# Batch 1 of the attention stage projected before the first maxima, with four score banks in turn for these and constants, weights and row zeroing issued later

## The chip, the cores and the metric

One Trainium2 chip, one of its cores. The metric is device time of one execution in microseconds (us): of the kernel before, the median of three runs. A profiled execution of the same kernel gives the rows below. The engines are TensorE (PE in the rows, PEld for its weight loads), VectorE (DVE), ScalarE (ACT), GpSimd (POOL) and SyncE (SP), whose queue issues nearly all transfers.

## The reference

The input x has 8 batches of 512 tokens with 128 features. Four layers are added to it, each on the layer-normed value:

- causal softmax attention with rotary embedding, 16 heads of width 8;
- a mixture of experts: 64 experts of hidden width 512, each token goes to its 3 best, at most 64 tokens an expert, in token order over the whole input;
- linear attention without softmax, scores divided by an exponential of a projection;
- the same mixture of experts again.

```
x = x + attn_a(layernorm(x)); x = x + ffn(layernorm(x))
x = x + attn_b(layernorm(x)); x = x + ffn(layernorm(x))
```

The change concerns the beginning of the first layer, and where some transfers for the later layers are issued.

## The kernel before

The engines run programs written by hand, which meet only at semaphores. The first layer is a pipeline over batches: in iteration `it`, batch a = it is normalised and projected (stage 0), batch b = it - 1 gets the row maxima of its scores (stage 1), batch c = it - 2 its scores, exponentials and products with v (stage 2), and batch d = it - 3 its output projection, residual and routing (stage 3). There are iterations 0 to 10, the first four written out. Each engine has its `a_body` for one iteration (lines 571, 798, 921, 1199 and 1475 for SP, GpSimd, ScalarE, VectorE and TensorE), and inside it a loop over 40 units `u`, one score bank of 512 columns each. `A_ORDER` (line 97) says at which unit TensorE does which extra step of which stage: the transposes `xt` at unit 4, the projections `q`, `qr`, `k`, `kr` at 6, 8, 12, 15 (`qr` and `kr` are the rotated halves), `v` at 17, the turning of the second-half maxima `mt1` at 2 and of the first-half ones `mt0` at 23. The steps take turns on PSUM banks 6 and 7, and `claim` waits for the reader of the step before on that bank.

**Maxima.** In stage 1, TensorE computes query-major scores into a bank and VectorE reduces it to four columns (line 1181). In iteration 1 nothing else runs beside it, and TensorE computes two heads' banks together (`both_halves`); VectorE waits for both of the pair. Three banks (PSUM 2 to 4) are used in turn, so the second bank of a pair waits for the reduction of the first bank of the pair before. After 20 reductions `join_maxima` combines a half (lines 1192 to 1197), `mt0` or `mt1` turns it, ScalarE copies it out (line 960), and SP writes it as rows into the query stack (`maxima_rows`, line 568). Iteration 2 may begin once all 40 reductions are done, the stacks of batch 1 have landed and the first-half maxima rows of batch 0 too.

**Operands.** q and k are multiplied by the rotary tables on VectorE (line 1214), split into three bf16 parts on GpSimd (`split`, lines 730 to 739, five instructions of 128x512 for q and five for k), written to memory by SP (`write_parts`, line 549, three transfers each) and read back as stacks `qstk` and `kstk`, whose row order differs (`load_stacks`, line 556, four transfers for each half of the heads). In iteration 0 the split of k is done by VectorE (lines 1099 to 1103).

**Layer norm of the first layer.** The statistics of batch 0's four tiles come at the start; those of the other 28 tiles after batch 0's projections (`first_statistics`, lines 1067 to 1072). GpSimd raises the variances to -1/2 (lines 671 and 694), VectorE multiplies out the factors (line 1077), ScalarE normalises batch 1 (line 897).

**GpSimd's constants.** Behind the power of the 28 columns, in iteration 0, GpSimd fills `vext` and the routing constants (`routing_constants`, from line 700).

**SP's queue.** Its order is: inputs; zeros for the two buckets (line 507); two of the nine row zeroings (line 511, 768 KB each, from a zeroed piece of `probs`); parts of batch 0; its first-half stacks. In iteration 1: second-half stacks; all constants of the later layers (24 transfers, lines 491 to 501); seven row zeroings; parts of batch 1; first-half maxima rows of batch 0; first-half stacks of batch 1. In iteration 2: second-half stacks of batch 1, second-half maxima rows, eight transfers of the first experts' weights (512 KB each, lines 521 and 522), then the parts of batch 2 and what follows. ScalarE, whose exponentials write into `probs`, waits at the start of iteration 2 for all zeroings.

Of the kernel before, what the change touches and what calls it, by code (L numbers as in the profile page):

```python
# [34 lines left out]
P = 128  # L35
# [25 lines left out]
EARLY_ROWS = 2  # L61
# [25 lines left out]
def key_place(h, i):  # L87

    for k, bank_ in enumerate(KEY_BANKS):
        for hh, ii, at, cols in bank_:  # L90
# [7 lines left out]
           ("wo", 13, 3), ("kr", 15, 0), ("v", 17, 0), ("xt2", 21, 3), ("mt0", 23, 1), ("lg", 26, 3), ("pos", 33, 3))  # L98
C_ORDER = (("ctx", 0, 3), ("n", 1, 1), ("wo", 2, 3), ("q", 3, 1), ("k", 4, 1), ("kt", 6, 1), ("vt", 7, 1),
# [86 lines left out]

def step_before(order, it, on, name):
# [12 lines left out]
def max_bank(k):  # L200


    return k % MAX_RING, MAX_RING if k >= MAX_RING else k + BANKS - max(m for m in range(BANKS) if m % MAX_RING == k)
# [27 lines left out]
def build(nc, x, Wq, Wk, Wv, Wo, Wqk, bqk, bWv, bv, Wn, bn, bWo, bo, gate_w, gate_b, w1, b1, w2, b2,  # L231
          cosT, sinT, out):
    ctx = ExitStack()
    with ctx:
# [146 lines left out]
        MX = bank[:, 2:5, :]  # L381
# [76 lines left out]
        ONES_READY, VAR1_READY, VAR1_REST_READY = 2, 3, 4  # L458
        CLEARED_READY = 2
        LN1_READY, SPLIT_EARLY, LN1_REST_READY = 1, 2, 3  # L460
# [17 lines left out]
        def _(sp):  # L478
# [30 lines left out]
            def zero_rows(b):  # L509

                sp.dma_start(y_d.rearrange("(b p r) d -> b p (r d)", p=P, r=TB * K)[b], cleared[:, 0:TB * K * D]) \
                    .then_inc(rows_zeroed, 16)
# [58 lines left out]
            def a_body(it, par, on):  # L571
# [4 lines left out]
                if static(it, 1):  # L576
                    load_constants()
                    for n in range(EARLY_ROWS, B + 1):
                        zero_rows(n)
                if on[2]:  # L580
                    maxima_rows(c, par, 1)
                if static(it, 2):
                    prefetch_weights(eb)
                if on[0]:
                    write_parts(sa, a, par, 0)
                    write_parts(sa, a, par, 1)
                if on[1]:
# [3 lines left out]
                if on[0]:  # L591
# [3 lines left out]
                    load_stacks(sa, par, 0)  # L595

# [34 lines left out]
            for n in range(EARLY_ROWS):  # L631
                zero_rows(n)
# [20 lines left out]
        def _(pool):  # L653
# [37 lines left out]
            def rest_of_power():  # L691

                pool.wait_ge(var1_ready, VAR1_REST_READY)
                nc.gpsimd.tensor_tensor(rstd1[:, TB:NT], var1[:, TB:NT], minus_half[:, TB:NT], ALU.pow) \
                    .then_inc(pow1_ready, 1)

            def routing_constants():

                for t in vext:
                    nc.gpsimd.memset(t[:, :, :, :], 1.0)  # L700
# [97 lines left out]
            def a_body(it, par, on):  # L798
# [15 lines left out]
                if static(it, 0):  # L814
                    pool.wait_ge(ln1_ready, SPLIT_EARLY)
                    fence().then_inc(sa["split_ready"], 1)
                    rest_of_power()
                    routing_constants()
                elif on[0]:
                    split(1, sa, a)  # L820
                if static(it, 3):
# [51 lines left out]
        def _(act):  # L873
# [47 lines left out]
            def a_body(it, par, on):  # L921
                a, b, c, d = it, it - 1, it - 2, it - 3
                steps = {u: (name, stage) for name, u, stage in A_ORDER}
# [825 lines left out]
```

## Time and profile before

| | |
|---|---|
| runs | median 1054.39 us, 1053.39 to 1056.63 (3 runs) |
| profiled execution | 1060.32 us, its span 1058.6 us |
| granted TensorE clock, mean | 0.843 |
| busy over the span | PE 751.6 us (71%), DVE 668.5 (63%), POOL 472.4 (45%), ACT 441.7 (42%) |
| PE busy by 40ths of the span, tenths, first ten | 3 3 5 8 8 9 8 8 8 8 |
| clock, same | 9 5 5 7 9 9 8 9 8 9 |

A slice is 26.5 us. The first three slices have the emptiest TensorE of the attention stage and its lowest clock. "Busy" of an engine is the time in which an instruction of it was under way; the clock is the share of 2.4 GHz that TensorE was granted.

### The profile page before, as it was taken

The page shows a single profiled execution, that of the slowest core. Times are in us where ns is not written, and L with a number is a line of the kernel's source. Part 1 is how long each engine was busy: PE and PEld are TensorE (multiplying, and loading weights), DVE is VectorE, ACT ScalarE, POOL GpSimd, SP SyncE. Part 2 cuts the span into 40 slices and gives each one's busy share as a digit, 9 for nine tenths or more (in the row PEclk, how much of TensorE's full clock was granted, in tenths as well). Part 3 has the DMA queues.
Part 4 walks back from the last instruction along what each step waited for, and adds up shares of the span by engine and source line. Part 5 has one row for each costly group of instructions (what it writes and reads, how often), then busy time and mean ns, then how long its engine had stood idle before and what let it go on. Part 6 is the DMA issues. An engine that isn't in the chain of part 4 may idle for free.

```text
span 1058.6 us, 24149 instructions
## 1 busy us (share of the span) xinstructions
PE 751.6 (71%) x8244; PEld 436.5 (41%) x8244; DVE 668.5 (63%) x1774; ACT 441.7 (42%) x906; POOL 472.4 (45%) x668
## 2 busy tenths in 40 slices
PE   3358898888789888940988827887788751688760
PEld 1123444444344444420545514665565631354440
DVE  5476889889688998333332334899998762232227
ACT  1004865656466666720433423443333211243326
POOL 6442250838183752355232320146666666333334
PEclk9557998989898898965999967999988875799985
DMA  8688422323131310050699743111110032399937
GB/s 325 147 277 229 110 67 57 107 45 108 37 98 37 99 38 4 3 182 5 208 348 343 259 159 129 32 47 55 45 39 7 6 108 78 112 345 346 315 98 271
DMA packets 112111, 140.91 MB, mean 133 GB/s; under 512 B 20569, under 2 KB 72764, under 8 KB 111760
## 3 DMA queue, kind: packets, MB, share of 16 engines
q1 hardware_dynamic: 103824, 131.50, 39.2%
q0 software_dynamic: 8192, 8.15, 2.6%
q8 instruction: 58, 0.95, 0.4%
q14 instruction: 37, 0.30, 0.1%
HBM read 105.13 MB, written 43.25 MB: 140 GB/s over the span
## 4 chain that ended last, share of the span: by engine, by line
PE 30%; DVE 24%; issue 21%; POOL 10%; DMA 8%; ACT 5%; SPq 1%; DVEq 1%; POOLq 0%; ACTq 0%
PE bank L1451 7%; DVE bmax L1181 5%; PE bank L1495 5%; PE bank L1409 4%; DMA expert_out<-probs,out_row 4%; POOL expert_out L793 3%; PE bank L1413 3%; POOL bucket L774 3%; DVE xres L1298 3%; PE bank L1659 2%; ACT xn L897 2%; DVE qstk L1312 2%; PE bank L1464 2%; PE bank L1609 2%; PE bank L1404 1%
## 5 line engine op out<-in xcount | busy, mean ns | idle before, releaser
L933 ACT ACTIVATE probs<-bank 128x512 f32<-128x512 f32 x320 | 181.2, 594 | 137.3 <-PE bank L1451 135.8
L774 POOL DMA_INDIRECT bucket<-xn,slot_u x192 | 193.6, 1008 | 62.3 <-issue 62.3
L1181 DVE TENSOR_REDUCE bmax<-bank 128x4 f32<-128x512 f32 x320 | 202.5, 678 | 23.2 <-PE bank L1451 21.9
L1451 PE MATMUL bank<-qstk,kstk 50*128 50x128 bf16 (+3 forms) x512 | 127.6, 320 | 45.9 <-DVE bmax L1181 27.6
L1451 PE MATMUL bank<-kstk,qstk 48*128 48x512 bf16 (+3 forms) x512 | 125.1, 337 | 36.7 <-DMA kstk<-parts_k 19.8
L744 POOL TENSOR_TENSOR pool_scratch<-minus_half 128x1 bf16<-128x1 f32 x98 | 19.3, 197 | 230.6 <-DVE probs L1279 121.0
L1451 PEld LDWEIGHTS bank<-qstk,kstk 50*128 50x128 bf16 x512 | 36.8, 97 | 142.3 <-DVE bmax L1181 59.0
L1495 PE MATMUL bank<-probs,vext 128*32 128x512 f32 (+3 forms) x1024 | 94.3, 470 | 0.2
L993 ACT ACTIVATE probs<-probs 128x512 f32<-128x512 f32 x64 | 40.3, 630 | 103.9 <-DVE probs L1270 98.7
L793 POOL DMA_INDIRECT expert_out<-probs,out_row x64 | 63.4, 991 | 35.8 <-POOL pool_scratch L744 20.3
L1279 DVE TENSOR_TENSOR probs<-bank,probs 128x128 f32<-128x128 f32 x64 | 18.6, 290 | 95.2 <-DMA expert_out<-probs,out_row 90.9
L1270 DVE TENSOR_TENSOR probs<-bank,b_s 128x512 f32<-128x512 f32 x64 | 44.3, 692 | 53.4 <-PE bank L1617 47.9
L1602 PE MATMUL bank<-ident,xb_s 128*128 128x128 f32 x64 | 21.8, 348 | 67.5 <-DMA xb_s<-bucket 45.8
L1451 PE MATMUL bank<-mask_k,near_k 64*128 64x128 bf16 (+1 forms) x320 | 69.3, 216 | 0.0
L1451 PE MATMUL bank<-mask_k,far_k 64*128 64x128 bf16 (+1 forms) x320 | 67.8, 212 | 0.0
L1451 PE MATMUL bank<-mask_q,near_q 64*128 64x128 bf16 (+1 forms) x320 | 67.2, 226 | 0.0
L897 ACT ACTIVATE xn<-xres,smean,spow 128x128 f32<-128x128 f32 (+1 forms) x96 | 39.5, 486 | 66.3 <-POOL smean L753 66.3
L1451 PE MATMUL bank<-mask_q,far_q 64*128 64x128 bf16 (+1 forms) x320 | 65.8, 221 | 0.0
L1404 PE MATMUL bank<-ident,xn 128*128 128x128 f32 x128 | 24.6, 324 | 54.4 <-ACT xn L897 54.1
L889 ACT ACTIVATE o_s<-bank 128x512 f32<-128x512 f32 x64 | 38.0, 593 | 50.0 <-PE bank L1644 43.0
L1617 PEld LDWEIGHTS bank<-ident,probs 128*128 128x128 f32 x256 | 36.1, 209 | 52.9 <-issue 51.2
L730 POOL TENSOR_TENSOR parts_qs<-rope_q 128x512 bf16<-128x512 f32 x8 | 10.2, 1274 | 101.3 <-DVE rope_q L1214 101.2
(219 smaller groups left out, 1846.8 us busy)
## 6 DMA issues: line engine op xcount, KB each, us to landing
w_own<-L_ffn_w SPq DMA_DIRECT2D x64, 512.0 KB, 5.6
qstk<-L_ffn_w SPq DMA_DIRECT2D x32, 512.0 KB, 5.4
kstk<-L_ffn_w SPq DMA_DIRECT2D x32, 512.0 KB, 5.6
yrows<-expert_out SPq DMA_DIRECT2D x13, 768.0 KB, 4.6
expert_out<-probs SPq DMA_DIRECT2D x9, 768.0 KB, 9.1
qstk<-parts_q SPq DMA_DIRECT2D x32, 192.0 KB
kstk<-parts_k SPq DMA_DIRECT2D x32, 192.0 KB
bucket<-probs SPq DMA_DIRECT2D x2, 2112.0 KB, 13.8
```

The costliest lines, as they stand in the source:

```text
L774: nc.gpsimd.indirect_dma_start(bucket[:, :], bass.IndirectOffsetOnAxis(ap=slot_u[dp][:, j:j + 1], axis=0), xn2[dp][:, j // K, :], None, bo ...
L793: nc.gpsimd.indirect_dma_start(y_d[:, :], bass.IndirectOffsetOnAxis(ap=out_row[:, at:at + 1], axis=0), y_s[:, 1 - par, :], None, bounds_ch ...
L889: nc.scalar.activation(o_s[:, g, :], O, ACT.Copy).then_inc(s["o_copied"], 1)
L897: last = nc.scalar.activation(dst[:, t, 0:D], flat(xres[:, bass.ds(tile0 + t, 1), :]), ACT.Identity, scale=factor(t), bias=offset(t))
L933: nc.scalar.activation(probs[:, j, :], SC[:, u % 2, :], ACT.Exp, scale=SCALE) \
L993: nc.scalar.activation(hact[:, par, :, :, :], hpre[:, par, :, :, :], ACT.Gelu) \
L1181: nc.vector.tensor_reduce(bmax[:, at:at + 4], tiles(MX[:, max_bank(k)[0], :]), AX.X, ALU.max) \
L1270: tt(hpre[:, par, :, :, :].rearrange("p a c n -> p (a c) n"), bank[:, 6 + par, :].rearrange("p (a n) -> p a n", n=CAP), b1_s[:, bass.ds(q ...
L1409: mm(dst, w, xnT[:, :], start=True, stop=True).then_inc(s["proj_full"], 1)
L1451: return mm(*operands[n], start=(n == 0), stop=(n == len(operands) - 1), skip_group_check=True)
L1495: last = mm(O[32 * j:32 * j + 32, P * i:S], vext[par][:, i, QG * g + j, :], probs[:, k, at:at + S - P * i], start=(i == 0), stop=(i == 2), ...
L1617: last = nc.tensor.transpose(bank[:, 6 + par, :].rearrange("p (t c n) -> p t c n", t=2, c=HC)[:, :, c, :], hrow[:, par, c:HID:HC], ident[: ...
```

## The change

- In iteration 1, `xt`, `q`, `qr`, `k` and `kr` of batch 1 are placed at units -5 to -1, in front of the first maxima, and `v` at unit 1.
- In iteration 1 the maxima use four banks in turn (PSUM 2, 3, 0, 1), which makes a pair wait only for the pair before the last. In the other iterations the ring is of three banks, as before.
- The statistics and factors of the 28 tiles are made in two steps: batch 1's four, then the other 24; GpSimd's power for the 24 comes after its splits in iteration 1, and VectorE waits for it at unit 10 of iteration 1. ScalarE asks for these factors at the start of iteration 2.
- GpSimd fills one `vext` in iteration 0 and the other, with the zeros in `yrows` and the routing constants, at the end of iteration 1.
- SP: in iteration 1, the parts of batch 1 follow the second-half stacks of batch 0, then the first-half stacks of batch 1, the first-half maxima rows, and last the constants. The weights go to the end of iteration 2. All nine row zeroings go to the end of iteration 3, from `yrows`.

The diff, with the unchanged lines around it cut:

```diff
@@ -58,7 +58,6 @@
 OUT_OF_RANGE = 8192.0
-EARLY_ROWS = 2
@@ -96,6 +95,7 @@
            ("wo", 13, 3), ("kr", 15, 0), ("v", 17, 0), ("xt2", 21, 3), ("mt0", 23, 1), ("lg", 26, 3), ("pos", 33, 3))
+A_FIRST = {"xt": -5, "q": -4, "qr": -3, "k": -2, "kr": -1, "v": 1}
 C_ORDER = (("ctx", 0, 3), ("n", 1, 1), ("wo", 2, 3), ("q", 3, 1), ("k", 4, 1), ("kt", 6, 1), ("vt", 7, 1),
@@ -184,6 +184,17 @@
+def a_steps(it):
+    first = A_FIRST if static(it, 1) else {}
+    return {first.get(name, u): (name, stage) for name, u, stage in A_ORDER}
+def a_units(it):
+    return range(-5 if static(it, 1) else 0, BANKS)
 def step_before(order, it, on, name):
@@ -197,10 +208,12 @@
-def max_bank(k):
-    return k % MAX_RING, MAX_RING if k >= MAX_RING else k + BANKS - max(m for m in range(BANKS) if m % MAX_RING == k)
+def max_bank(it, k):
+    if static(it, 1):
+        return (2, 3, 0, 1)[k % 4], 4
+    return 2 + k % MAX_RING, MAX_RING if k >= MAX_RING else k + BANKS - max(m for m in range(BANKS) if m % MAX_RING == k)
@@ -378,7 +391,6 @@
         SC = bank[:, 0:4, :]
-        MX = bank[:, 2:5, :]
         ST = bank[:, 4, 0:(TB - 1) * P]
@@ -455,9 +467,9 @@
         IDENT_READY, MASKS_READY, ROUTING_READY = 1, 3, 4
-        ONES_READY, VAR1_READY, VAR1_REST_READY = 2, 3, 4
+        ONES_READY, VAR1_READY, VAR1_SECOND_READY, VAR1_REST_READY = 2, 3, 4, 5
         CLEARED_READY = 2
-        LN1_READY, SPLIT_EARLY, LN1_REST_READY = 1, 2, 3
+        LN1_READY, SPLIT_EARLY, LN1_SECOND_READY, LN1_REST_READY = 1, 2, 3, 4
         WEIGHTS_READY, LATE_READY = 1, 3
@@ -508,7 +520,7 @@
-                sp.dma_start(y_d.rearrange("(b p r) d -> b p (r d)", p=P, r=TB * K)[b], cleared[:, 0:TB * K * D]) \
+                sp.dma_start(y_d.rearrange("(b p r) d -> b p (r d)", p=P, r=TB * K)[b], flat(yrows[0])) \
                     .then_inc(rows_zeroed, 16)
@@ -573,17 +585,17 @@
                     load_stacks(sa, 1 - par, 1)
-                if static(it, 1):
-                    load_constants()
-                    for n in range(EARLY_ROWS, B + 1):
-                        zero_rows(n)
                 if on[2]:
                     maxima_rows(c, par, 1)
-                if static(it, 2):
-                    prefetch_weights(eb)
                 if on[0]:
...
                     write_parts(sa, a, par, 1)
+                if static(it, 1):
+                    sp.wait_ge(sa["parts_written"], (a + 1) * 2 * PART_DMAS * 16)
+                    load_stacks(sa, par, 0)
+                    maxima_rows(b, 1 - par, 0)
+                    load_constants()
+                    return
                 if on[1]:
@@ -593,6 +605,12 @@
                     load_stacks(sa, par, 0)
+                if static(it, 2):
+                    prefetch_weights(eb)
+                if static(it, 3):
+                    sp.wait_ge(consts_ready, ROUTING_READY)
+                    for n in range(B + 1):
+                        zero_rows(n)
@@ -628,8 +646,6 @@
             zero_buckets()
-            for n in range(EARLY_ROWS):
-                zero_rows(n)
             expert_phase(eb, lambda: over_batches(sp, 4, a_body), (sa["score_full"], B * BANKS),
@@ -688,16 +704,16 @@
-            def rest_of_power():
-                pool.wait_ge(var1_ready, VAR1_REST_READY)
-                nc.gpsimd.tensor_tensor(rstd1[:, TB:NT], var1[:, TB:NT], minus_half[:, TB:NT], ALU.pow) \
+            def more_power(t0, t1, ready):
+                pool.wait_ge(var1_ready, ready)
+                nc.gpsimd.tensor_tensor(rstd1[:, t0:t1], var1[:, t0:t1], minus_half[:, t0:t1], ALU.pow) \
                     .then_inc(pow1_ready, 1)
...
-                for t in vext:
-                    nc.gpsimd.memset(t[:, :, :, :], 1.0)
+                nc.gpsimd.memset(vext[1][:, :, :, :], 1.0)
+                nc.gpsimd.memset(yrows[0][:, :, :], 0.0)
                 nc.gpsimd.memset(sel_o[:, :], 0.0)
@@ -814,10 +830,13 @@
                     fence().then_inc(sa["split_ready"], 1)
-                    rest_of_power()
-                    routing_constants()
+                    more_power(TB, 2 * TB, VAR1_SECOND_READY)
+                    link(nc.gpsimd.memset(vext[0][:, :, :, :], 1.0))
                 elif on[0]:
                     split(1, sa, a)
+                if static(it, 1):
+                    more_power(2 * TB, NT, VAR1_REST_READY)
+                    routing_constants()
                 if static(it, 3):
@@ -920,8 +939,8 @@
                 a, b, c, d = it, it - 1, it - 2, it - 3
-                steps = {u: (name, stage) for name, u, stage in A_ORDER}
-                for u in range(BANKS):
+                steps = a_steps(it)
+                for u in a_units(it):
                     g, j = divmod(u, GROUP_BANKS)
@@ -929,15 +948,16 @@
                             act.wait_ge(bucket_zeroed, BUCKET_ZERO_DMAS * 16)
-                            act.wait_ge(rows_zeroed, (B + 1) * 16)
                         nc.scalar.activation(probs[:, j, :], SC[:, u % 2, :], ACT.Exp, scale=SCALE) \
...
                                      (sa["out_full"], c))
-                    if u == 0 and static(it, 1):
+                    if u == 0 and static(it, 2):
                         act.wait_ge(ln1_ready, LN1_REST_READY)
-                    if u == 0 and on[0]:
+                    if u == a_units(it)[0] and static(it, 1):
+                        act.wait_ge(ln1_ready, LN1_SECOND_READY)
+                    if u == a_units(it)[0] and on[0]:
                         wait(act, sa["xt_full"], a)
@@ -1178,7 +1198,7 @@
                 dve.wait_ge(sa["max_full"], b * BANKS + k + 1 + pair)
-                nc.vector.tensor_reduce(bmax[:, at:at + 4], tiles(MX[:, max_bank(k)[0], :]), AX.X, ALU.max) \
+                nc.vector.tensor_reduce(bmax[:, at:at + 4], tiles(bank[:, max_bank(it, k)[0], :]), AX.X, ALU.max) \
                     .then_inc(sa["max_done"], 1)
@@ -1198,8 +1218,8 @@
                 a, b, c, d = it, it - 1, it - 2, it - 3
-                rope_slots = [u for name, u, _ in A_ORDER if name in ("q", "qr", "k", "kr")]
-                for u in range(BANKS):
+                rope_slots = [u for u, (name, _) in a_steps(it).items() if name in ("q", "qr", "k", "kr")]
+                for u in a_units(it):
                     if u == 0 and on[2]:
@@ -1217,8 +1237,11 @@
                         dve.wait_ge(x_rest_dma, 16)
-                        first_statistics(TB, NT)
-                        first_factors(TB, NT, 2)
+                        first_statistics(TB, 2 * TB)
+                        first_factors(TB, 2 * TB, 2)
+                        first_statistics(2 * TB, NT)
+                    if u == 10 and static(it, 1):
+                        first_factors(2 * TB, NT, 3)
                     if u == 0 and static(it, 3):
@@ -1241,7 +1264,7 @@
                         find_slots(ra, 0, d, 1 - par)
-                    if on[1]:
+                    if on[1] and u >= 0:
                         maxima(it, b, u)
@@ -1474,7 +1497,7 @@
                 a, b, c, d = it, it - 1, it - 2, it - 3
-                steps = {u: (name, stage) for name, u, stage in A_ORDER}
+                steps = a_steps(it)
                 if static(it, 1):
@@ -1500,14 +1523,14 @@
                     group, k = max_unit(it, u)
-                    return score_operands(MX[:, max_bank(u)[0], :], qstk[1 - par], kstk[1 - par],
+                    return score_operands(bank[:, max_bank(it, u)[0], :], qstk[1 - par], kstk[1 - par],
                                           QG * group + 2 * (k // 5), QUERY_BANKS[k % 5], KR, True)
...
                     for v in (u, u + 1):
-                        wait(pe, sa["max_done"], b * BANKS + v - max_bank(v)[1] + 1)
+                        wait(pe, sa["max_done"], b * BANKS + v - max_bank(it, v)[1] + 1)
                     first, second = query_operands(u), query_operands(u + 1)
@@ -1518,14 +1541,14 @@
-                for u in range(BANKS):
+                for u in a_units(it):
                     g, j = divmod(u, GROUP_BANKS)
...
                         keys_ = score_operands(SC[:, u % 2, :], kstk[par], qstk[par], QG * g, KEY_BANKS[j], KM, False)
-                    if on[1]:
+                    if on[1] and u >= 0:
                         if u in (0, BANKS // 2):
@@ -1533,7 +1556,7 @@
                             queries_ = query_operands(u)
-                            wait(pe, sa["max_done"], b * BANKS + u - max_bank(u)[1] + 1)
+                            wait(pe, sa["max_done"], b * BANKS + u - max_bank(it, u)[1] + 1)
                     if on[2]:
```

## Rows read from the trace of the kernel before

**Rows 1.** Busy time by stretch: core 0, us, busy time (instructions) per engine, clock, DMA share, GB/s

```profile
39.81:84.65 44.84, 25.92 (x169) 12.21 (x170) 30.30 (x55) 1.78 (x3) 17.75 (x32) 0.54 0.77 207
84.65:123.45 38.80, 35.84 (x424) 18.24 (x428) 28.51 (x51) 26.16 (x50) 11.89 (x10) 0.88 0.61 185
171.12:219.59 48.47, 41.34 (x498) 21.21 (x502) 43.07 (x104) 30.29 (x60) 27.48 (x33) 0.93 0.31 83
84.65:94.10 9.45, 8.57 (x66) 4.26 (x67) 4.26 (x8) 5.94 (x13) 0.00 (x0) 0.50 0.53 87
```

**Rows 2.** Chain that ended last, 45 to 85 us: start, us, what

```profile
45.59 2.06 PE bank L1409 x2
...
79.39 5.16 DMA kstk<-parts_k
84.65 0.70 PE bank L1451 x5
```

**Rows 3.** Timeline, 5 to 12 us: start, us, engine, line, operation, count, [idle before]

```profile
5.12 0.81 DVE L1067 BATCH_NORM_STATS2 bn<-xres 128x6 f32<-128x128 f32 x4
...
6.62 1.04 POOL L671 TENSOR_TENSOR rstd<-var,minus_half 128x4 f32<-128x4 f32 x1 [0.39 <-DVE var L1072]
...
7.99 1.65 ACT L897 ACTIVATE xn<-xres,mean,rstd 128x128 f32<-128x128 f32 x4 [0.72 <-DVE mean L1077]
...
9.78 1.08 PE L1404 MATMUL bank<-ident,xn 128*128 128x128 f32 x4 [3.27 <-ACT xn L897]
...
10.90 0.60 ACT L883 ACTIVATE xnT<-bank 128x512 f32<-128x512 f32 x1 [1.27 <-PE bank L1404]
```

**Rows 4.** Timeline, 25 to 38 us, VectorE and GpSimd

```profile
25.05 5.50 DVE L1067 BATCH_NORM_STATS2 bn<-xres 128x6 f32<-128x128 f32 x28
...
30.59 1.95 DVE L1070 BATCH_NORM_AGGREGATE stat<-bn 128x2 f32<-128x6 f32 x28
...
32.84 4.81 POOL L694 TENSOR_TENSOR rstd<-var,minus_half 128x28 f32<-128x28 f32 x1 [7.43 <-DVE var L1072]
37.60 3.55 POOL L700 MEMSET vext<- 128x2048 f32 x2
```

**Rows 5.** Timeline, 62 to 69 us, VectorE and GpSimd, split of batch 1's keys

```profile
62.07 0.69 DVE L1214 TENSOR_TENSOR rope_k<-bank,cossin 128x512 f32<-128x512 f32 x1 [1.31 <-PE bank L1409]
...
62.90 1.28 POOL L730 TENSOR_TENSOR parts_ks<-rope_k 128x512 bf16<-128x512 f32 x1 [4.03 <-DVE rope_k L1214]
...
67.82 1.15 POOL L739 TENSOR_TENSOR parts_ks<-rope_k,parts_ks 128x512 bf16<-128x512 f32 x1
```

**Rows 6.** Timeline, reductions of maxima banks beside TensorE, in two iterations

```profile
71.00 1.29 DVE L1181 TENSOR_REDUCE bmax<-bank 128x4 f32<-128x512 f32 x2 [0.31 <-PE bank L1451]
...
71.84 0.61 PE L1451 MATMUL bank<-kstk,qstk 48*128 48x384 bf16 x4 [0.88 <-DVE bmax L1181]
...
72.70 1.29 DVE L1181 TENSOR_REDUCE bmax<-bank 128x4 f32<-128x512 f32 x2 [0.41 <-PE bank L1451]
...
117.20 3.84 DVE L1181 TENSOR_REDUCE bmax<-bank 128x4 f32<-128x512 f32 x6 [0.60 <-PE bank L1451]
```

**Rows 7.** Timeline, VectorE, ends of the two joins of maxima

```profile
66.74 1.05 DVE L1197 TENSOR_TENSOR msplit<-negm,msplit 128x32 bf16<-128x32 f32 x1
...
84.04 0.42 DVE L1192 TENSOR_REDUCE negm<-bmax 128x8 f32<-128x32 f32 x4
...
84.71 0.19 DVE L1197 TENSOR_TENSOR msplit<-negm,msplit 128x32 bf16<-128x32 f32 x1
```

**Rows 8.** Timeline of SP's queue, 37 to 64 us: the constants' first and the zeroings

```profile
37.26 0.44 SPq L491 DMA_DIRECT2D wq_s<-L_attn_b_Wqk  x1
...
51.08 12.73 SPq L511 DMA_DIRECT2D expert_out<-probs  x7
```

**Rows 9.** Timeline, a turning of first-half maxima, and SP's last stack load of iteration 3

```profile
111.19 0.39 PE L1471 MATMUL bank<-ident_b,msplit 128*16 128x128 bf16 x4
...
157.96 0.93 SPq L556 DMA_DIRECT2D kstk<-parts_k  x2
```


## The prediction

> **What bounds the kernel now.** I read the mean load of the stretches first, then the chain of waits, then the timeline of each engine in the first 90 us. The attention stage is a pipeline of iterations, each of which moves one batch one stage further. The stretches show where it is thin [rows 1]. Iteration 1 lasts from 39.81 to 84.65 us and holds 25.9 us of TensorE, 30.3 us of VectorE and 1.8 us of ScalarE in 44.8 us; its clock is 0.54, that is, nearly all of it at 1.2 of the two levels 1.2 and 2.4 GHz. Iteration 2 has 35.8 us of TensorE in 38.8 us. So in iteration 1 no engine is full: TensorE and VectorE hand each other work in turn. Two chains close it within 0.6 us of each other. One is the maxima: the last of 40 bank reductions ends at 84.0, just in front of the join at 84.04 [rows 7]. The other is the operands of batch 1: four projections between the maxima, GpSimd's split, the write to memory and the load of the stacks, which lands at 84.55 [rows 2]. The chain of waits names the second, but removing it alone would be worth 0.6 us. The change touches both.
>
> **The ring of four banks.** Before, a pair of banks waits until the first of the pair before it is reduced, so the two engines alternate: a pair every 1.70 us (71.00 to 72.70), of which VectorE works 1.29 and then waits 0.41 for TensorE [rows 6]. With four banks TensorE fills one pair while VectorE empties the other. TensorE needs about 0.9 us a pair even at 1.2 GHz, less than 1.29, so VectorE sets the pace. What it does when fed is seen in iteration 2: six reductions in 3.84 us, 0.64 us each [rows 6]. The price of a fed reduction is thus between 0.64 and 0.85 (half of 1.70); I take 0.64, since with four banks VectorE is fed as those six were.
>
> **Batch 1 in front.** Its start needs its own four tiles' factors. They begin where VectorE now starts on all 28 tiles, at 25.05 [rows 4]. For batch 0 the same steps are seen: from the start of the statistics it is 2.87 us to the normalisation, 4.66 to the transposes and 6.38 to the end of the evacuation [rows 3]. So GpSimd's small power ends near 27.7 and xnT stands at 31.4. VectorE meanwhile does the other 24 tiles: 24/28 of (5.50 + 1.95) and 0.2 for the variance, 6.6 us, from 27.9 to 34.5 [rows 4]. A projection at 1.2 GHz takes 2.06 us [rows 2]: q and qr are done at 35.6, their rotary products on VectorE (0.69 each [rows 5]) at 36.3. k and kr share a bank and alternate with VectorE: 36.35 + 2.06 + 0.7 + 2.06 + 0.7 gives 41.9. TensorE is free for the first maxima at 41.2 instead of 39.81; the v projection follows the first pair.
>
> **The wait that the change adds.** VectorE now stops ahead of bank 10 until GpSimd has raised the other 24 variances, and GpSimd does that only after both splits of batch 1. GpSimd: the q split can start 0.14 us after the rotary product, 36.45, and lasts from 62.90 to 68.97 in the rows, 6.07 us [rows 5]; it ends at 42.5. The k split finds its operand ready at 41.9 and ends at 48.6. The power over 28 columns took 4.81 us, over 4 columns 1.04 [rows 3, 4]: 0.157 us a column, so 4.18 for 24, end at 52.9. VectorE by then has done ten banks: first pair near 42.0 to 43.3, the v projection and the second pair of TensorE until 44.4, four fed pairs until 49.5. It waits some 3.5 us; behind it stand reductions 10 to 39, TensorE (its four banks full), and the start of iteration 2. VectorE goes on at 53.1. So the start of the maxima does not matter here within 3.5 us; GpSimd's chain does.
>
> **The sum.** 53.1 + 30 x 0.64 = 72.3. One join of 20 maxima lies in between: 0.86 us undisturbed (84.04 to 84.90), 1.7 where GpSimd's split ran beside it, its last instruction 1.05 instead of 0.19 [rows 7]. It falls near 59.5 and GpSimd is then at memsets and selects, so I take 0.86: 73.2, and 0.1 to the first matmul of iteration 2: **73.3 instead of 84.65, a gain of 11.3 us**. The row on the subtract of the join is the case for a rule of the Trainium skill, "SBUF — State Buffer", section "Who interferes with whom": a VectorE instruction with two SBUF inputs contends with a GpSimd instruction that reads SBUF, and not with one that only writes. The trace agrees: 1.05 us beside the split and 0.19 alone [rows 7]. By that rule a join that met a split again would make the sum 0.9 us more.
>
> **Do the other inputs of iteration 2 come in time?** The k parts leave at 48.6; three issues, the write, four issues and the load took from 69.0 to 84.55, 15.6 us, with a queue full of zeroings ahead of them [rows 2, 5, 8]. Even at that price the first-half stacks of batch 1 land at 64.2. The first-half maxima rows follow the join at 60.4 and some 1.3 us of turning and evacuation: landed by about 67. Both are before 73.3. Then SP issues the constants: 13.8 us for all of them (37.26 to 51.08 [rows 8]), until about 78. The second-half stacks of batch 1 are behind them and land near 85. They are wanted at unit 20 of iteration 2; the turning at unit 23 came 26.5 us after that iteration's start [rows 9], so the want is near 73.3 + 23 = 96, with 11 us in hand. If that cover were gone, every us would be lost in full.
>
> **Zeroings and weights.** Seven row zeroings took 12.73 us of SP's queue, 1.82 each [rows 8]; nine take 16.4. In iteration 3 they follow its last stack load, issued to 158.9 [rows 9], then to 147.6, so SP is free at 164. Iteration 4 starts at 171.12 [rows 1], then 159.8: its second-half stacks are issued 4 us late and land by some 175, wanted about 25 us after its start, 185. Cost nothing, 10 us in hand. The weights' eight transfers go behind the stack load of iteration 2 and have the same cover in iteration 3. ScalarE's wait on the zeroings goes away; they had been issued by 63.8 [rows 8], so nothing is gained. GpSimd's new memset lies behind the power: two memsets of 2048 columns took 3.55 us [rows 4], this one has 1536, and GpSimd's next needed work is in iteration 2. All cost 0.
>
> Everything after iteration 2's start moves by the same amount, since it waits for work and not for a date. The profiled execution took 1060.32 us (span 1058.6), 5.9 above the median of 1054.39; it would give 1049.0 (span 1047.3). Against the median: 1054.39 - 11.3 = **1043.1 us**. About 0.3% (3 us) is what a measurement of this kernel can tell from no change.
>
> **Rivals.**
> 1. *The clock rises earlier* (0.12). Iteration 2's first 9.45 us run at 1.2 GHz with 8.57 us of TensorE and 5.94 us of ScalarE [rows 1]. TensorE will be denser in the fed loop (0.9 of 1.29 us instead of 0.9 of 1.70), and if it comes in at 2.4 GHz, ScalarE bounds those 9.45 us: up to 3.5 us more, 1039.6. Against it: in the present loop the level stayed low. The Trainium skill, "TensorE: Matmul & The Clock Gate", section "A second HAM failure mode: psum-queue depth-cycling", says that cycling through PSUM banks with micro-idles makes the clock swing between both levels; in this trace the loop of iteration 1 stays at the lower level nearly throughout, clock 0.54 [rows 1].
> 2. *The ring does not do what it says* (0.08): something else keeps the pair at 1.70 us, 15 x (1.70 - 1.28) = 6.3 us back: 1049.4. Against it: the waits of both engines name only each other [rows 6].
> 3. *Part comes back in iterations 2 to 4* (0.10): the constants or the weights hold a stack load for some us beyond its cover; 2 to 8 us of gain left, 1046 to 1052; a fifth of this case within 0.3%.
> 4. *Slower: the zeroings in iteration 3* (0.05). Nine transfers behind which the second-half stacks of batch 3 stand. It decides once SP is over 10 us later than worked out, and loses the whole gain at 21. At 4.6 us a zeroing instead of 1.82, 25 us more, the time would be 1054.4 + 4 = 1058. Against it: the measured 1.82 was in the same queue.
> 5. *Same* (0.03): the gain of iteration 1 is real and all waited away in iteration 2: 1054.
>
> Forecast 0.62. The range takes in rivals 1 and 2 and most of 3: 1039.5 to 1049.5. Faster 0.90 (forecast, 1, 2, four fifths of 3), same 0.05, slower 0.05.
>
> **What would show it.** Right: first matmul of iteration 2 at 73.3, one wait of VectorE of 3 to 4 us ahead of its eleventh reduction with GpSimd's power as its releaser, reductions 0.64 us apart behind it, first matmul of the maxima near 41.2, row zeroings near 148 to 164 with no wait for stacks on TensorE behind them, all of the difference before 74 us. Wrong: reductions still in pairs with gaps of 0.4; TensorE waiting for a DMA at unit 20 of iterations 2 to 4; iteration 2 longer than 38.8 us.

## The result and the profile after

The changed kernel takes 1043.86 us (median of 20 runs), beside 1055.19 for the kernel before on the same chip (20 runs). The comparison leaves disturbed runs out and gives a ratio of 0.990, 95% interval 0.9885 to 0.9915: 9.0 to 12.1 us faster. A second comparison gave 0.9877 (0.9845 to 0.9909). The forecast was 1043.1, a gain of 11.3.

First the page of the profile of the changed kernel: the span, the busy times, and TensorE with its clock in 40 slices.

```profile
span 1037.0 us, 24154 instructions
...
PE 748.5 (72%) x8244; PEld 435.7 (42%) x8244; DVE 667.1 (64%) x1776; ACT 441.5 (43%) x906; POOL 473.8 (46%) x670
...
PE   3469989897988888821988927888888751698860
...
PEclk9659999898889898955999968998888875799985
```

The busy times are those of before within half a per cent; only idle time went. The two profiled spans differ by 21.6 us, twice the gain of the medians, so they have to be compared in parts. Up to the start of iteration 2 the difference is 13.3 us: it starts at 71.32 instead of 84.65. From there to the first weights that are loaded into the query stacks, at the end of the attention stage, it takes 366.4 us after and 367.9 before. From there to the end it is 599.3 us after and 606.0 before; but a second profile of the changed kernel has 606.3 there and one of the kernel before 603.3. So these last 6.7 us are variation between executions, in phases that the change doesn't touch.

The same stretches as in [rows 1] (columns as there), iteration 1, iteration 2, and the first 9.45 us of iteration 2:

```profile
38.75:71.32 32.57, 15.48 (x158) 8.85 (x157) 25.82 (x50) 1.18 (x2) 20.08 (x30) 0.60 0.29 83
71.32:109.54 38.22, 35.24 (x424) 18.01 (x428) 29.09 (x55) 26.28 (x51) 11.89 (x10) 0.90 0.51 111
...
71.32:80.77 9.45, 8.56 (x67) 4.21 (x67) 4.72 (x12) 6.47 (x13) 0.00 (x0) 0.58 0.27 30
```

Iteration 1 went from 44.84 us to 32.57, its VectorE from 68% busy to 79%. Iteration 2 has kept its length, 38.2 us to 38.8, and its first 9.45 us are for the most part at the lower level of the clock still (0.58, and 0.53 in a second profile; before 0.50).

The timeline of the changed kernel, all engines, from the normalisation of batch 1 to the first matmul of iteration 2:

```profile
27.59 1.65 ACT L916 ACTIVATE xn<-xres,mean,rstd 128x128 f32<-128x128 f32 x4 [7.33 <-DVE mean L1097]
...
31.25 3.75 PE L1432 MATMUL bank<-xnT,wT 128*128 128x512 f32 x4 [0.78 <-ACT xnT L902]
...
35.04 0.69 DVE L1234 TENSOR_TENSOR rope_q<-bank,cossin 128x512 f32<-128x512 f32 x1 [0.30 <-PE bank L1432]
...
35.88 1.27 POOL L746 TENSOR_TENSOR parts_qs<-rope_q 128x512 bf16<-128x512 f32 x1 [5.93 <-DVE rope_q L1234]
...
37.69 1.13 PE L1432 MATMUL bank<-xnT,wT 128*128 128x512 f32 x2 [0.78 <-DVE rope_k L1234]
38.75 0.39 PE L1474 MATMUL bank<-kstk,qstk 48*128 48x512 bf16 x2
...
39.47 6.20 DVE L1201 TENSOR_REDUCE bmax<-bank 128x4 f32<-128x512 f32 x10
...
46.80 1.15 POOL L755 TENSOR_TENSOR parts_ks<-rope_k,parts_ks 128x512 bf16<-128x512 f32 x1
47.91 4.17 POOL L710 TENSOR_TENSOR rstd<-var,minus_half 128x24 f32<-128x24 f32 x1
...
52.12 0.18 DVE L1097 SCALAR_TENSOR_TENSOR mean<-stat,rstd 128x24 f32<-128x24 f32 x1 [6.46 <-POOL rstd L710]
52.22 6.06 DVE L1201 TENSOR_REDUCE bmax<-bank 128x4 f32<-128x512 f32 x10
58.32 0.42 DVE L1212 TENSOR_REDUCE negm<-bmax 128x8 f32<-128x32 f32 x4
...
59.14 12.04 DVE L1201 TENSOR_REDUCE bmax<-bank 128x4 f32<-128x512 f32 x20
...
71.32 0.58 PE L1474 MATMUL bank<-qstk,kstk 50*128 50x512 bf16 x1 [1.57 <-DVE bmax L1201]
```

Read it from the end. Iteration 2 waits for VectorE, which reduces 20 banks in 12.04 us, a bank each 0.60 us, without a gap; before that the join, and ten more in 6.06. Ahead of these stands the wait, 6.46 us with GpSimd's power as its releaser. That power began the moment the second split ended (46.80 + 1.15), and the first split began right behind the second rotary product (35.04 + 0.69).

SP's queue of the changed kernel: parts of batch 1, its first-half stacks, the first constant, the second-half stacks, the nine zeroings of iteration 3 and the first stack load of iteration 4:

```profile
41.97 1.58 SPq L561 DMA_DIRECT2D parts_q<-parts_qs  x3
47.98 1.33 SPq L561 DMA_DIRECT2D parts_k<-parts_ks  x3
51.38 0.81 SPq L568 DMA_DIRECT2D qstk<-parts_q  x2
...
63.29 0.44 SPq L503 DMA_DIRECT2D wq_s<-L_attn_b_Wqk  x1
...
77.64 6.60 SPq L568 DMA_DIRECT2D qstk<-parts_q  x2
...
146.41 9.29 SPq L523 DMA_DIRECT2D expert_out<-yrows  x9
158.67 1.62 SPq L568 DMA_DIRECT2D qstk<-parts_q  x2
```

The parts leave as soon as they are split; before, they stood behind the zeroings until 63.8 [rows 8]. No engine waits for a transfer in iterations 1 to 4.

### The profile page after: what moved, and what is told of

Same layout as the page of the kernel before. It is cut to its first block, busy times and chain, and to the rows that moved or that the text cites. A ratio compares the mean times of both kernels' runs of the same rounds, so it can differ in the third digit from the quotient of the medians.

```text
span 1037.0 us, 24154 instructions
## 1 busy us (share of the span) xinstructions
PE 748.5 (72%) x8244; PEld 435.7 (42%) x8244; DVE 667.1 (64%) x1776; ACT 441.5 (43%) x906; POOL 473.8 (46%) x670
## 4 chain that ended last, share of the span: by engine, by line
PE 31%; DVE 25%; issue 21%; POOL 10%; DMA 6%; ACT 5%; DVEq 1%; POOLq 0%; SPq 0%; ACTq 0%
PE bank L1474 8%; DVE bmax L1201 6%; PE bank L1518 5%; PE bank L1432 4%; DMA expert_out<-probs,out_row 4%; POOL expert_out L809 3%; PE bank L1436 3%; POOL bucket L790 3%; DVE xres L1321 3%; ACT xn L916 2%; PE bank L1682 2%; DVE qstk L1335 2%; PE bank L1487 2%; DVE st L1135 1%; PE bank L1427 1%
## 5 line engine op out<-in xcount | busy, mean ns | idle before, releaser
L760 POOL TENSOR_TENSOR pool_scratch<-minus_half 128x1 bf16<-128x1 f32 x98 | 19.2, 196 | 225.2 <-DVE probs L1302 116.5
L1625 PE MATMUL bank<-ident,xb_s 128*128 128x128 f32 x64 | 21.4, 341 | 64.4 <-DMA xb_s<-bucket 45.7
## 6 DMA issues: line engine op xcount, KB each, us to landing
bucket<-probs SPq DMA_DIRECT2D x2, 2112.0 KB, 13.3
```

## The experiments

Where nothing else is said, the measure is the start of iteration 2, the first matmul from `qstk` to `kstk`: 84.65 before (84.36 in the second profile of that kernel, the run `e0_before_again`), 71.32 after.

> The kernel before, unchanged, to see how much the start of iteration 2 varies between executions: 84.65 in the first profile. Expected 83 to 85; if it is 82 or less, the gain of the change at that point is smaller than the 13.3 us that the two first profiles show.

It was 84.36, in an execution of 1053.97 us.

**The ring alone.**

```diff
-    return k % MAX_RING, ...
+    if static(it, 1):
+        return (2, 3, 0, 1)[k % 4], 4
+    return 2 + k % MAX_RING, ...
```

> The kernel before with one edit: four maxima banks in iteration 1 (PSUM 2, 3, 0, 1). My theory: two chains closed iteration 1 together, so the ring alone is worth little. VectorE should end its 40 reductions near 72 to 75 us, and the first matmul of iteration 2 stays near 82 to 84.6, waiting for the stacks of batch 1, whose parts SP cannot write before its zeroings are issued (63.8). Ratio to before 0.997 to 1.0. Rival, the alternation of TensorE and VectorE was the bound and the ring is the gain: iteration 2 starts near 76 and the ratio is 0.992 or less.

Ratio 0.9973 (0.9948 to 0.9998). From the timeline, VectorE's second twenty reductions and TensorE's first matmul of iteration 2:

```profile
59.60 12.04 DVE L1182 TENSOR_REDUCE bmax<-bank 128x4 f32<-128x512 f32 x20
...
82.72 0.58 PE L1452 MATMUL bank<-qstk,kstk 50*128 50x512 bf16 x1 [12.50 <-DMA kstk<-parts_k]
```

The ring did what it should, 0.60 us a reduction without a gap. But VectorE had then been done for 10 us, and TensorE waited 12.50 us for the stacks. The ring alone gave 1.6 to 1.9 us at iteration 2 (beside 84.36 and 84.65); the rival falls.

**The change without the ring.**

```diff
     if static(it, 1):
-        return (2, 3, 0, 1)[k % 4], 4
+        return 2 + k % 3, 3
```

> The changed kernel with the ring of iteration 1 back at three banks. My theory: the ten reductions ahead of GpSimd's power still fit (39.5 + 5 x 1.65 = 47.8, before 52.1), the 30 behind it cost 15 x 1.65 = 24.8 instead of 18: first matmul of iteration 2 at 77.5 to 78.5 instead of 71.3, 6 to 7 us over the changed kernel (some 1050), ratio to before near 0.996. Rival, the gain came from the earlier projections and the queue alone: iteration 2 starts at 73 or earlier.

Iteration 2 started at 77.71, the ratio was 0.9965 (0.9932 to 0.9999). So the ring is worth 6.4 us on top of the rest, where it was worth 1.6 to 1.9 alone, and the rest without the ring gives 6.7 to 6.9.

**The old order of SP's queue.** Left out of the cut below: two zeroings in front of iteration 0, the old source of the zeros, and ScalarE's wait for all zeroings are back too.

```diff
                     load_stacks(sa, 1 - par, 1)
+                if static(it, 1):
+                    load_constants()
+                    for n in range(2, B + 1):
+                        zero_rows(n)
...
                     maxima_rows(b, 1 - par, 0)
-                    load_constants()
                     return
...
-                if static(it, 3):
-                    sp.wait_ge(consts_ready, ROUTING_READY)
-                    for n in range(B + 1):
-                        zero_rows(n)
```

> The changed kernel with SP's order of before for constants and row zeroings: two zeroings in front, then in iteration 1 the constants and seven zeroings ahead of the parts of batch 1, from the zeroed piece of probs, with ScalarE's wait at iteration 2. Projections in front, four banks and both steps of statistics stay. My theory: the parts of batch 1 are split by 48 but leave only behind the zeroings, near 64 to 71, and the stacks land at 81 to 84; the first matmul of iteration 2 is there instead of at 71.3, and the run is 10 to 12 us over the changed kernel, ratio to before 0.996 to 1.0. Rival, the order of the queue hides and ring and early projections carry the gain: iteration 2 starts at 71 to 75.

Iteration 2 started at 83.22, and TensorE had then waited 12.90 us for a transfer. No ratio was formed for it; its profiled execution took 1056.04 us, no less than the kernel before (median 1055.46 on the same chip). Its chain, from SP's last zeroing on (SPq L561 are the parts, L580 the maxima rows):

```profile
63.29 1.24 SPq L523
64.57 1.26 SPq L561
...
71.15 5.17 DMA parts_k<-parts_ks
80.20 2.98 DMA qstk<-mbuf
```

With ring and projections as in the change, the queue's order is worth 11.9 us. The ring shortens the chain of maxima, the queue's order that of the operands, and iteration 2 waits for the later of the two: what shortens the maxima gave next to nothing without the new order (1.6 to 1.9 the ring alone, 1.1 to 1.4 ring and early projections together), while the new order with the early projections and without the ring gave 6.7 to 6.9. The new order by itself wasn't run.

**The projections at their old units.**

```diff
-A_FIRST = {"xt": -5, "q": -4, "qr": -3, "k": -2, "kr": -1, "v": 1}
+A_FIRST = {}
...
-    return range(-5 if static(it, 1) else 0, BANKS)
+    return range(0, BANKS)
...
-                    if u == 10 and static(it, 1):
+                    if u == BANKS - 1 and static(it, 1):
```

> The changed kernel with batch 1's transposes and projections at their old units 4 to 17 between the maxima (VectorE's factors of the 24 tiles then at unit 39, since GpSimd's power would otherwise wait for a product behind it). My theory, after the run with the factors at unit 20: the place of the projections is worth little once queue and ring are as in the changed kernel, because the maxima then begin at 34 to 36, when the stacks land, and the projections fill TensorE's idle time: first matmul of iteration 2 at 65 to 69. Rival, the projections in front are what shortens iteration 1: it starts at 74 or later.

Iteration 2 started at 68.83, 2.5 us before the changed kernel; ratio to before 0.9889 (0.9835 to 0.9942). This edit does two things at once, as it also moves VectorE's wait from unit 10 to unit 39, where the power has long been done. So 68.83 doesn't say what the early projections are worth. For that the runs further down are needed, which keep them early and have no wait at unit 10 either. They start iteration 2 at 68.04; and once the join's cast is out of the way of GpSimd's memsets at 64.97 with the k projections at 2.4 GHz, at 67.97 and 68.70 with these at 1.2. Early projections are thus worth between 0.1 and 3.9 us. The timeline of the run with the old units, VectorE and GpSimd, shows what holds it:

```profile
41.91 0.69 DVE L1234 TENSOR_TENSOR rope_q<-bank,cossin 128x512 f32<-128x512 f32 x1 [2.38 <-PE bank L1432]
...
54.31 1.16 POOL L753 TENSOR_TENSOR parts_ks<-rope_k,parts_ks 128x512 bf16<-128x512 f32 x1
...
55.08 0.43 DVE L1216 CAST msplit<-negm 128x32 bf16<-128x32 f32 x1
...
55.54 1.08 DVE L1217 TENSOR_TENSOR msplit<-negm,msplit 128x32 bf16<-128x32 f32 x1
```

Its first reduction began at 35.85, 3.6 us earlier than in the changed kernel, but VectorE then waited 4.0 us in all for projections (2.38 of them here), and its join fell beside the split of the keys, where it took 1.9 us instead of 0.8. The expectation, 65 to 69, was met; its reason, that the place of the projections is worth little, doesn't hold beside the 64.97.

**The wait at unit 10.**

```diff
-                    if u == 10 and static(it, 1):
+                    if u == BANKS // 2 and static(it, 1):
                         first_factors(2 * TB, NT, 3)
```

> The changed kernel with VectorE's wait for GpSimd's power of the 24 variances moved from unit 10 to unit 20 of iteration 1, behind the join. In the changed kernel this wait held VectorE for 6.5 us (45.7 to 52.1). My theory: nothing else is late by then, so reductions run through, power is done at 52.1 when VectorE gets there near 52.7, and the first matmul of iteration 2 comes at 64.5 to 65.5 instead of 71.3; some 6 us under the changed kernel (1037 to 1038), ratio to before near 0.984. Rival, the stacks or maxima rows take over: TensorE waits for a DMA at the start of iteration 2 and most of the 6 us is lost.

Ratio 0.9841 (0.9805 to 0.9877). The wait was gone, but iteration 2 started at 68.04, 3.3 us earlier and not 6. No transfer was waited for, so the rival isn't the reason. The timeline of VectorE and GpSimd:

```profile
51.98 0.42 DVE L1212 TENSOR_REDUCE negm<-bmax 128x8 f32<-128x32 f32 x4
...
52.34 1.79 POOL L715 MEMSET vext<- 128x2048 f32 x1
...
52.44 3.18 DVE L1216 CAST msplit<-negm 128x32 bf16<-128x32 f32 x1
...
54.08 1.37 POOL L716 MEMSET yrows<- 128x1536 f32 x1
...
55.46 0.12 POOL L718 MEMSET sel_d<- 128x32 f32 x1
...
55.65 0.19 DVE L1217 TENSOR_TENSOR msplit<-negm,msplit 128x32 bf16<-128x32 f32 x1
```

The cast of 32 columns, 0.18 us in the join of the changed kernel, took 3.18, and ended at 55.62, 0.17 us after the second of the two large memsets and 0.04 after the second of two small ones behind them. Moving the wait had moved the join under GpSimd's memsets. The first attempt to show that:

```diff
-                nc.gpsimd.memset(vext[1][:, :, :, :], 1.0)
-                nc.gpsimd.memset(yrows[0][:, :, :], 0.0)
                 nc.gpsimd.memset(sel_o[:, :], 0.0)
...
+                link(nc.gpsimd.memset(vext[1][:, :, :, :], 1.0))
+                link(nc.gpsimd.memset(yrows[0][:, :, :], 0.0))
                 fence().then_inc(consts_ready, 1)
```

> The run with the factors at unit 20, with GpSimd's two large memsets (vext 1.79 us, yrows 1.37) behind the small constants and selects instead of in front of them. In that run the join's cast on VectorE took 3.18 us instead of 0.18, from 52.44 to 55.62, and the two memsets ran from 52.34 to 55.45. Theory: the cast was held by the memsets; it takes under 1 us here, and the first matmul of iteration 2 comes at 65 to 66 instead of 68.0. Rival, the cast was held by something else (the loads of the stacks were issued at 52.25 to 54.07, the power ended at 52.37): it takes about 3 us again and iteration 2 starts at 68.

The cast took 0.18 us, yet iteration 2 started at 67.97 and not at the 65 to 66 expected. In this execution the k projections had run at 1.2 GHz and the join came at 54.91, so that the memsets in their old place would have been nearly over: the run doesn't decide it. Ratio 0.9848 (0.980 to 0.9896). The next two do, with memsets so long that the join meets them in any case, and once with another instruction for the cast (both with the factors at unit 20):

```diff
                 nc.gpsimd.memset(yrows[0][:, :, :], 0.0)
+                nc.gpsimd.memset(yrows[1][:, :, :], 0.0)
+                nc.gpsimd.memset(ptmp[:, :, :, :], 0.0)
+                nc.gpsimd.memset(rden[:, :], 0.0)
+                nc.gpsimd.memset(attnT[:, :], 0.0)
+                nc.gpsimd.memset(logit[:, :, :], 0.0)
```

> The run with the factors at unit 20, with five further memsets on GpSimd behind the two large ones (yrows 1, ptmp, rden, attnT, logit, about 3.2 us together, buffers that nothing uses before iteration 3), so that memsets run from 52.3 to about 58.6 whatever the clock does to the join. Theory: VectorE's cast of the join is held by the memsets, all that follow one another, and ends within 0.3 us of the end of the last one, near 58.6; it takes 3 to 6 us and the first matmul of iteration 2 comes near 71. Rival, the 3.18 us had another cause: the cast takes 3 us or less and ends at 55.6, or takes 0.2.

```diff
-                link(nc.vector.tensor_copy(high, whole))
+                link(tt(high, whole, whole, ALU.max))
```

> The same, with the cast (a copy of float32 to bf16) written as the maximum of the operand with itself, a tensor-tensor instruction with the same result. Theory: a copy is held by memsets and a tensor-tensor instruction is not; it takes 0.2 to 0.3 us beside the same memsets, and the first matmul of iteration 2 comes at 65 (k projections at 2.4 GHz) or 68 (at 1.2 GHz). Rival, any VectorE instruction from SBUF is held: it takes 3 to 6 us as in the run beside it.

The timelines of VectorE and GpSimd, of the first of the two and then of the second:

```profile
55.30 3.56 DVE L1221 CAST msplit<-negm 128x32 bf16<-128x32 f32 x1
...
56.77 0.73 POOL L718 MEMSET ptmp<- 128x768 f32 x1
...
58.38 0.30 POOL L721 MEMSET logit<- 128x256 f32 x1
...
58.70 0.12 POOL L723 MEMSET sel_d<- 128x32 f32 x1
```

```profile
55.66 1.37 POOL L717 MEMSET yrows<- 128x1536 f32 x1
...
56.09 0.19 DVE L1221 TENSOR_TENSOR msplit<-negm 128x32 bf16<-128x32 f32 x1
...
56.98 0.73 POOL L718 MEMSET ptmp<- 128x768 f32 x1
```

The cast began under the first memset of yrows and ended at 58.86, 0.18 us after the last of five more and 0.04 after the second of the small ones. The maximum, with the same result, took 0.19 beside the same memsets. Iteration 2 started at 71.28 and 68.70; in both the k projections were at 1.2 GHz. The first of the two took 1061.7 us in all: its iteration 8 began at the changed kernel's time (358.03; 357.94 there), and the first weights at the end of the attention stage were loaded 17.7 us later than there (455.46; 437.74), where nothing was edited. There is one execution of each, so their totals say nothing.

**The candidate,** with the factors at unit 20 and the maximum for the cast, beside the changed kernel on the same chip:

> The candidate: the changed kernel with the factors at unit 20 and the cast of the join written as a maximum with itself, nothing else. Iteration 2 starts at 65 where the k projections ran at 2.4 GHz and at 68 where they ran at 1.2, against 71.3 in the changed kernel; median 1037 to 1040, ratio to before near 0.984. Rival: the time is no better than that of the changed kernel, ratio 0.99.

> The changed kernel unchanged, beside the candidate on one chip. Theory: whether its k projections run at 1.2 or 2.4 GHz does not matter, since VectorE waits for GpSimd's power until 52.1 in any case: first matmul of iteration 2 at 71.0 to 72.0 in this execution too. Ratio to before 0.988 to 0.992.

TensorE's first matmul of iteration 2 in the candidate, and VectorE's end of the wait at unit 10 in the changed kernel:

```profile
64.97 0.58 PE L1474 MATMUL bank<-qstk,kstk 50*128 50x512 bf16 x1 [1.57 <-DVE bmax L1201]
```

```profile
52.46 0.18 DVE L1098 SCALAR_TENSOR_TENSOR mean<-stat,rstd 128x24 f32<-128x24 f32 x1 [3.65 <-POOL rstd L711]
```

The candidate's iteration 2 starts at 64.97, 6.4 us before that of the changed kernel in its first profile and 6.7 before the second (71.63). Ratios to before: 0.9846 (0.9823 to 0.987) and 0.9877 (0.9845 to 0.9909). The intervals overlap, but both hang on the same runs of the kernel before. Set beside each other, the candidate's four executions took 1038.16 to 1040.64 us and the seven of the changed kernel that its ratio rests on 1040.74 to 1048.83. So it is shown that iteration 2 starts earlier, and the times speak for a lower total, some 4 us by the medians (1040.03 and 1043.97), on few executions. From the run with the cast, 68.04, to the candidate it is 3.07 us; the cast had lost 3.00, and in both runs the k projections were at 2.4 GHz. At 1.2 GHz less is gained: the last run with more memsets has the candidate's two edits too, and started iteration 2 at 68.70, 2.9 us before the second profile of the changed kernel. In the second profile of the changed kernel the k projections were at 1.2 GHz, the first maxima came 2.3 us later, and the wait was 3.65 us instead of 6.46; its end moved by 0.34 us.

**The statistics in one.**

```diff
-                        first_statistics(TB, 2 * TB)
-                        first_factors(TB, 2 * TB, 2)
-                        first_statistics(2 * TB, NT)
-                    if u == 10 and static(it, 1):
-                        first_factors(2 * TB, NT, 3)
+                        first_statistics(TB, NT)
+                        first_factors(TB, NT, 2)
...
-                    more_power(TB, 2 * TB, VAR1_SECOND_READY)
+                    more_power(TB, NT, VAR1_SECOND_READY)
...
-                    more_power(2 * TB, NT, VAR1_REST_READY)
```

> The changed kernel with the statistics and factors of the 28 tiles made in one go in iteration 0 again, so batch 1's normalisation starts near 37.9 instead of 27.6 and no power stands behind GpSimd's splits. My theory: the projections and first maxima come 10 us later (near 49), but VectorE's wait of 6.5 us goes too, so iteration 2 starts near 75, only 3 to 4.5 us later than in the changed kernel. Rival, the start of the projections decides: iteration 2 starts 10 us later, near 81.

Iteration 2 started at 78.05, 6.7 us later than in the changed kernel, between the two expectations (75 and 81); ratio 0.9897 (0.9852 to 0.9941). VectorE:

```profile
51.09 0.69 DVE L1231 TENSOR_TENSOR rope_k<-bank,cossin 128x512 f32<-128x512 f32 x1 [2.17 <-PE bank L1426]
51.76 1.29 DVE L1198 TENSOR_REDUCE bmax<-bank 128x4 f32<-128x512 f32 x2
53.91 10.86 DVE L1198 TENSOR_REDUCE bmax<-bank 128x4 f32<-128x512 f32 x18 [0.86 <-PE bank L1468]
...
65.87 12.04 DVE L1198 TENSOR_REDUCE bmax<-bank 128x4 f32<-128x512 f32 x20
```

The wait was gone as expected, and what was gained by that was 3.3 us of the 10. My estimate of the first maxima (49) had left out that the k projections, at 1.2 GHz here, alternate with VectorE at 2.86 us each. It was the right mechanism, and 3 us too short.

## Why the prediction was right, and where its terms were off

- **Both chains end iteration 1.** Right. The ring alone gave 1.6 to 1.9 us, ring and early projections with the old queue order 1.1 to 1.4 us (83.22 against 84.36 and 84.65), queue order and early projections without the ring 6.7 to 6.9, and all together 12.7 to 13.3.
- **VectorE sets the pace with four banks.** Right, with a size off: 0.60 us a reduction (12.04 for 20) where I took 0.64 from six of iteration 2 [rows 6]. Over 30 that is 1.1 us (6.06 + 12.04 for 19.2), the largest error of the sum. With three banks the same 30 cost 6.4 us more; I had put 6.3 on it.
- **Batch 1's start.** Normalisation at 27.59 (forecast 27.9), rotary product of qr done at 35.73 (36.3). The first maxima came at 38.75 and not 41.2: the k projections took 1.13 us and not 2.06, as TensorE was at 2.4 GHz by then. It didn't count, as forecast: the second profile had them at the lower level and the start of iteration 2 differed by 0.3 us.
- **The wait that the change adds.** At its place, with its releaser; end at 52.12 (forecast 53.1), length 6.46 and 3.65 us for 3.5. The power took 4.17 (4.18). The wait was longer in the first profile because the first ten reductions were done by 45.7 and not by 49.5.
- **The join.** 0.82 us (0.86). Moved next to other GpSimd work it can cost 3 us and more, by an instruction that I hadn't looked at: I priced its subtract beside a split, and not its cast beside a memset.
- **Start of iteration 2.** 71.3 and 71.6 for 73.3, so the gain at this point was 12.7 to 13.3 us and not 11.3. Of the 2.0 us in the first profile 0.9 are the end of the wait and 1.1 the reductions, both in the same direction. The gain of the whole, forecast as the same number, was 11.3 us by the medians. The interval of the first comparison, 9.0 to 12.1 us, holds the forecast and not the 12.7 to 13.3; that of the second, 9.6 to 16.4, holds both. Where the difference went isn't shown, as the starts are from two profiles of each kernel and the medians from 20 runs of each. That forecast and medians agree to a tenth is luck.
- **Constants, weights, zeroings cost nothing.** Right: no wait on a transfer, iteration 2 as long as before. The sizes were off on both sides. Nine zeroings took 9.29 us of the queue and not 16.4; why they were issued faster than before wasn't tested. The second-half stacks were still being issued at 85.2, where I had them landed, as their first two waited 6.6 us behind the constants. They were wanted near 95 (forecast 96), so less cover was left than the 11 us of the forecast.
- **The rivals.** The clock rose little earlier in iteration 2 (0.58 and 0.53 over its first 9.45 us, 0.50 before), far from the case of the first rival. The ring did what it says. Nothing came back in iterations 2 to 4, as far as two profiles of each kernel can tell: from ScalarE's first exponential of iteration 2 to that of iteration 5 it took 137.1 and 135.6 us, before 136.2 and 137.2.

## What to carry to other kernels

Where two chains end a phase together, shortening one is worth only their distance: here 1.1 to 1.9 us for ring and early projections, which shorten the maxima, as long as the operands came late. Once the queue let the operands through, the same ring was worth 6.4. Price each chain to its end before you choose the edit, and the pair together. And look at what an added wait holds up: a wait for a value that is needed 25 us later stood in the middle of the chain that set the end, and moving it, with one cast rewritten, brought the end forward by another 6.4 us with the k projections at 2.4 GHz, and by 2.9 with them at 1.2.

## What the runs showed of the hardware

A small cast on VectorE (128 x 32, float32 to bf16, 0.18 us alone) was held by GpSimd's memsets for 3.18 and 3.56 us, and not for one of them but until a row of memsets had ended, one behind the other: it found no gap between them. A tensor-tensor maximum of the same operand in its place took 0.19 us. The Trainium skill, "SBUF — State Buffer", section "Who interferes with whom", from which the prediction took another rule, says that a copy or cast can enter a mode in which it contends with GpSimd, and that the one that comes second is blocked until the first finishes. The measurement agrees on who is blocked; here the cast stayed blocked past the first memset, through two large ones in one run and through the rest of seven in the other.

In both runs it ended 0.04 us after a small memset (0.12 us), the last in front of an instruction of another kind. In the run with the old units the same cast ran into a split instruction, and ended 0.04 us after that one's end (55.51 and 55.47), though the next split instruction had begun at 55.43: there it did get in between two. So whether a row holds the cast to its end differed with GpSimd's instructions; what decides it wasn't tested.

The level of TensorE's clock in the projections of batch 1 differed between executions of one and the same kernel: the k projections took 1.13 us in one profile of the changed kernel, while in the other the gaps ahead of their rotary products were 2.17 instead of 1.22 us. TensorE's instructions ahead of them were the same in both.
